# A two-layer decoder on one core: scores and maxima over 128 rows in the first slots, with new step tables

## The chip, the core and the metric

The kernel runs on one core of a Trainium2 chip. The core has TensorE (matmuls and transposes, which write PSUM), VectorE, ScalarE, GpSimd (GpSimd has little to do here) and SyncE, which issues the DMAs. All work is written by hand as one instruction stream for each engine; semaphores are the only link between them. The time is device microseconds of one execution of the whole program; the time of a kernel is the median of its runs.

## What is computed

Two sequences (`B=2`) of `S=512` tokens, `D=128` wide, pass through six blocks, each with a layer norm ahead and a residual behind:

```
x = x + self_attention(norm(x))            # block 0: 1 head of 128
x = x + cross_attention(norm(x), ctx)      # block 1: 16 heads of 8, 77 context keys, masked
x = x + experts(norm(x))                   # block 2: 8 experts, the best 2 of a token, 256 wide
x = x + retention(norm(x))                 # block 3: 16 heads of 8, decay mask, gated
x = x + cached_attention(norm(x), ctx)     # block 4: 16 heads of 8, 77 past + 512 new keys
x = x + sine_ffn(norm(x))                  # block 5: 512 wide, sine of the hidden, relu
```

What the change touches most is block 4:

```
k = concat([past_k, x @ wk.T]);  v = concat([past_v, x @ wv.T])
scores = q . k / sqrt(8)         # by head; no causal mask, invalid past keys at -1e30
out = softmax(scores) @ v        # then the output projection
```

## The kernel before, in words

**Tiling of block 4.** The 16 heads lie in 4 slots of 4 groups. A slot `s` of sequence `b` is unit `j = 4*b + s`, so j runs from 0 to 7; "slot 0" below is j = 0 and "slot 1" j = 1. `qst` holds the queries of a slot, 32 partitions for each group g: the 8 numbers of a head as halves of high and low parts. `kw[:, j % KR, g]` holds the keys of group g; it is filled by DMAs from the key stacks `kst`, and is zero in all partitions but the 32 of group g. `kbd` holds the 77 past keys in the same way. `rows_of(g)` gives the 64-partition half in which the group's 32 rows lie, and every score and maximum matmul contracts over that half alone. Two matmuls on different halves (groups g and g+2) are issued one behind the other.

**Maxima, scores, values.** For each slot the row maxima of the scores come first: queries on the partitions, 512 keys on the free axis, one TENSOR_REDUCE of VectorE for each tile (`Mn` for the new keys, `Mp` for the past). In slot 0 this is `max_tile`, a bank at a time (L574 past, L577 new: four chunks of queries by four groups); in the other slots `max_twin`, two groups in a pair of banks (L591 past, L596 new). The maxima of slot j+1 are issued between the scores of slot j, `MAX_PACE` 1.25 steps ahead. The scores themselves are keys by queries: `score_alone` (L610, one bank each) while maxima of slot 1 are due beside them, `score_tile` (L622, a pair of banks) elsewhere. ScalarE takes the exponentials (L1635 of one bank, L1638 of a pair), and `values` (L645) multiplies them with the values. Before the scores the maxima are transposed and stacked under the queries (L559).

**Order of the work.** Each engine's program is a set of generators `begin(l, b)`, `bulk(l, b)` and `end(l, b)` for block l and sequence b, each cut into steps by `yield`. `weave` runs them in pairs: while sequence 0 is in one unit, sequence 1 is in another, and `merge(counts, main, side)` (L410) takes `counts[k]` steps of the side stream behind step k of the main stream. The counts come from the table `ORDER`, one list for each engine and stage: "rise" is blocks 0 to 2 of sequence 0 against those of sequence 1, (2,1) to (4,1) are the units after that, and "close" is the end. Beside the step (4,0) run the maxima of slot 0 and the last part of the retention of sequence 1; beside "close" runs block 5 of sequence 0 with the last slots of sequence 1.

**Retention.** L950 and L954 to L956 are its scores on and off the diagonal; VectorE masks the diagonal ones (L1502) and ScalarE takes the absolute values and copies the others (L1848, L1853); L967 and L982/L985 are the far and near sums on TensorE.

**Matmuls without use.** `claim(pe, key, ring)` takes a PSUM tile; it waits until the tile's earlier holders are drained, and then issues `AWAKE[key]` matmuls of a constant tile `still` (L260) into it, whose result is overwritten. There are 67 in all, in front of tiles that the table names.

**Other lines.** L498 transposes the normed input, L503 is a projection in feature-major form (for block 5 the first layer), L508 one in token-major form, L519 and L520 make the stacks for queries and keys out of high and low parts (`expand`), L855 to L876 are self-attention, L896 to L910 the experts, L697 and L709 block 1's scores and values. L1110 of VectorE scales the normed input `xn`, with a power from GpSimd (L1889), and ScalarE's L1616 copies its transpose `xnT` from PSUM.

Of the kernel before, what the change touches and what calls it, by code (L numbers as in the profile page):

```python
# [80 lines left out]
def offsets(pairs):  # L81
    at, out = 0, {}
    for name, n in pairs:
# [16 lines left out]
    ("dve", "rise"): (  # L100
# [3 lines left out]
    ("dve", 2, 1): (5, 0, 0, 0, 4, 0, 0, 0, 2, 0, 0, 1, 1, 3, 0, 0, 1, 5),  # L104
    ("dve", 3, 0): (1, 0, 1, 2, 1, 0, 2, 1, 6, 0, 1, 1),
    ("dve", 3, 1): (0, 0, 0, 0, 0, 5, 1, 0, 0, 1, 3, 0, 13, 0, 3),
    ("dve", 4, 0): (2, 1, 0, 1, 2, 0, 0, 2, 0, 3, 1, 0, 0, 0, 3, 0, 1, 2, 0, 0, 0, 0, 1),
    ("dve", 4, 1): (
        0, 0, 0, 0, 0, 0, 2, 1, 0, 0, 0, 0, 0, 1, 0, 0, 2, 0, 0, 0, 0, 1, 0, 0, 0, 0, 1, 2, 1, 0, 1, 0, 0,
        0, 1, 0, 0, 0, 0, 0, 1),  # L110
    ("dve", "close"): (1, 0, 0, 0, 3, 0, 1, 0, 0, 0, 1, 2, 0, 0, 0, 0, 0, 6),
    ("act", "rise"): (
# [20 lines left out]
def decoder(nc, x, ctx_kd, lens, maskb, par, half, out):  # L133
# [3 lines left out]
    with stack:  # L137
# [62 lines left out]
        on, onT = Osb, qT  # L200
# [133 lines left out]
        def rows_of(g):  # L334

            return slice(64 * (g // 2), 64 * (g // 2) + 64)
# [150 lines left out]
        def _(pe):  # L487
# [74 lines left out]
            def max_tile(tag, j, c, g):  # L562

                b, s = j // SL, j % SL
# [10 lines left out]
                else:  # L575
                    r = rows_of(g)
# [1538 lines left out]
```

## Time and profile before

| | |
|---|---|
| median of 3 runs | 425.2 us (424.9 to 427.0) |
| the profiled execution | 424.15 us, of which the profile's span is 422.4 us |
| mean granted clock of TensorE | 0.983 |
| busy in the span | TensorE 377.4 us (89%), VectorE 282.1 (67%), ScalarE 241.4 (57%), GpSimd 38.7 (9%) |
| chain that ended last, by engine | TensorE 65%, VectorE 20%, ScalarE 10% |

Times in the rows are microseconds from the start of the span. PE is TensorE, PEld its loading of weights, DVE VectorE, ACT ScalarE. A row of a timeline has the start, the length, the engine, the line, the operation, `out<-in`, the shape (`64*128 64x512`: weights of 64 rows by 128 columns, data of 64 rows by 512) and the number of instructions; in brackets stands how long the engine waited before it and for whom. A mean of the whole span hides stages of different kinds: the first 170 us (blocks 0 to 2) are TensorE's, slots 0 and 1 of block 4 lie from about 247 to 290, and the last 125 us are scores and exponentials.

### The profile page before, as it was taken

To read this page: it belongs to the slowest core of one execution; us is meant where nothing else is said; L and a number is where in the kernel's file an instruction comes from. 1 tells how busy PE (TensorE), PEld (TensorE's weight loads), DVE (VectorE), ACT (ScalarE), POOL (GpSimd) and SP (SyncE) were. 2 spreads that over 40 slices of the span, in tenths; PEclk is the share of its full clock that TensorE was granted. 3 is DMA by queue.
4 is the path that set the end of the run, shared out by engine and by line. 5 is a ranking of instruction groups with operands and counts; after the bars stand their busy time and mean duration, and the time that the engine had idled before them with its cause. 6 is when DMAs were issued, how large, how long until landed. Compare 5 with 4: busy or idle time off the path is not lost.

```text
span 422.4 us, 7479 instructions
## 1 busy us (share of the span) xinstructions
PE 377.4 (89%) x2863; PEld 196.0 (46%) x2863; DVE 282.1 (67%) x627; ACT 241.4 (57%) x416; POOL 38.7 (9%) x39
## 2 busy tenths in 40 slices
PE   7978986899998999899997889787999999999887
PEld 3654633435785767656664434412232223222346
DVE  5466645843376653586469547799579999959376
ACT  1525564385324426375776554476777775687845
POOL 3940020000000100010001200021000000020020
PEclk9999999999999999999999989959999999999999
DMA  7900000000000000300100010000000000000001
GB/s 246 369 5 15 2 0 2 0 1 2 2 0 5 11 2 22 114 4 1 40 14 2 2 38 13 3 1 2 12 14 12 2 13 2 0 2 2 0 2 50
DMA packets 9143, 10.86 MB, mean 26 GB/s; under 512 B 3835, under 2 KB 8085, under 8 KB 8725
## 3 DMA queue, kind: packets, MB, share of 16 engines
q1 hardware_dynamic: 9109, 10.39, 7.6%
q8 instruction: 23, 0.38, 0.4%
q14 instruction: 11, 0.09, 0.1%
HBM read 7.45 MB, written 0.52 MB: 19 GB/s over the span
## 4 chain that ended last, share of the span: by engine, by line
PE 65%; DVE 20%; ACT 10%; issue 3%; POOL 0%; DVEq 0%; ACTq 0%
PE one L896 7%; PE one L645 6%; DVE Mn L1177 5%; PE one L503 4%; PE one L260 3%; PE pair L910 3%; PE one L610 3%; PE one L910 3%; PE one L967 2%; PE one L508 2%; PE one L519 2%; PE one L876 2%; PE pair L697 2%; DVE Mp L1177 2%; PE one L982 2%
## 5 line engine op out<-in xcount | busy, mean ns | idle before, releaser
L1635 ACT ACTIVATE big<-one 128x512 f32<-128x512 f32 (+1 forms) x112 | 59.2, 600 | 23.0 <-PE one L610 22.7
L1177 DVE TENSOR_REDUCE Mn<-pair 128x2 f32<-128x1024 f32 x56 | 66.3, 1218 | 5.0 <-PE pair L596 4.7
L645 PE MATMUL one<-big,vst 128*32 128x512 f32 (+1 forms) x320 | 44.4, 627 | 1.9 <-ACT PT L1616 1.6
L1889 POOL TENSOR_TENSOR rstd<-veps,neghalf 128x4 f32<-128x4 f32 x12 | 12.2, 1018 | 250.1 <-DVE veps L1104 250.1
L896 PEld LDWEIGHTS one<-params,big 128*128 128x128 f32 x256 | 30.5, 192 | 5.0 <-issue 4.6
L610 PE MATMUL one<-qst,kw 64*128 64x512 f16 x92 | 29.1, 403 | 3.8 <-ACT big L1635 1.9
L1502 DVE TENSOR_TENSOR big<-one,params 128x512 f32<-128x512 f32 x32 | 21.8, 688 | 16.0 <-PE one L950 15.6
L896 PE MATMUL one<-params,big 128*128 128x128 f32 x256 | 31.3, 276 | 0.0
L1487 DVE TENSOR_TENSOR big<-one,big 128x512 f32<-128x512 f32 x24 | 15.4, 685 | 19.3 <-PE one L929 19.3
L596 PE MATMUL pair<-kw,qst 64*128 64x512 f16 x112 | 25.7, 398 | 2.3 <-DVE Mn L1177 1.5
L1848 ACT ACTIVATE big<-big 128x512 f32<-128x512 f32 x32 | 20.1, 628 | 11.2 <-DVE big L1502 11.0
L1853 ACT ACTIVATE Aoff<-pair 128x768 f32<-128x768 f32 x24 | 19.3, 804 | 12.1 <-PE one L967 12.0
L1638 ACT ACTIVATE big<-pair 128x1024 f32<-128x1024 f32 (+1 forms) x24 | 23.0, 1022 | 5.0 <-PE pair L622 4.7
L1660 ACT ACTIVATE big<-pair 77x512 f32<-77x512 f32 x32 | 18.1, 590 | 10.0 <-PE pair L697 9.7
L503 PE MATMUL one<-xnT,params 128*128 128x512 f32 x38 | 18.8, 614 | 3.6 <-ACT xnT L1616 3.6
L1616 ACT ACTIVATE xnT<-one 128x512 f32<-128x512 f32 x11 | 6.6, 598 | 26.8 <-PE one L498 26.8
L1110 DVE TENSOR_SCALAR xn<-X,mv,rstd 128x128 f32<-128x128 f32 x48 | 13.4, 343 | 8.7 <-POOL rstd L1889 8.6
L610 PEld LDWEIGHTS one<-qst,kw 64*128 64x128 f16 x92 | 7.0, 94 | 26.0 <-issue 9.2
L260 PE MATMUL one<-still 128*128 128x512 f16 x56 | 15.4, 418 | 3.2 <-DVE lo L1137 1.6
L954 PE MATMUL pair<-qst,kw 128*128 128x384 f16 x32 | 11.0, 343 | 7.3 <-ACT Aoff L1853 6.7
L1832 ACT ACTIVATE big<-pair,params 128x512 f32<-128x512 f32 x17 | 11.4, 684 | 10.3 <-DVE big L1487 9.2
L910 PE MATMUL pair<-xnT,params 128*128 128x512 f32 x34 | 17.0, 597 | 0.0
(319 smaller groups left out, 773.8 us busy)
## 6 DMA issues: line engine op xcount, KB each, us to landing
kw<-kst SPq DMA_DIRECT2D x64, 32.0 KB, 1.8
params<-par_dram SPq DMA_DIRECT2D x1, 1408.0 KB, 13.9
params<-par_dram SPq DMA_DIRECT2D x1, 1116.0 KB, 9.3
params<-par_dram SPq DMA_DIRECT2D x1, 1024.0 KB, 11.1
params<-par_dram SPq DMA_DIRECT2D x1, 904.0 KB, 6.7
halves<-half_dram SPq DMA_DIRECT2D x1, 800.0 KB, 7.8
params<-par_dram SPq DMA_DIRECT2D x1, 526.0 KB, 14.7
X<-x_dram SPq DMA_DIRECT2D x2, 256.0 KB, 3.0
```

The lines of the kernel that those rows point to most:

```text
L260: pe.matmul(t.ap, still[:, 0:128], still[:, :], start=True, stop=True)
L503: pe.matmul(t.ap[:, 0:n], w, xnT[:, b] if rhs is None else rhs, start=True, stop=True).then_inc(t.filled, 1)
L596: mm = pe.matmul(t.wide[:, i], qst[r, b, s, c * 128:(c + 1) * 128], kw[r, j % KR, g], start=True, stop=True)
L610: pe.matmul(t.ap[0:nk], keys, qst[r, b, s], start=True, stop=True).then_inc(t.filled, 1)
L645: mm = pe.matmul(t.ap[32 * g:32 * g + 32], window(vst[0:nk, b, k], 4 * g + s), big[0:nk, 2 * buf + g // 2], start=first, stop=last)
L896: mm = pe.matmul(y.ap[:, c * 128:(c + 1) * 128], big[:, buf, c * 128:(c + 1) * 128], par_of("c_w2")[:, (2 * e + hf) * 128:(2 * e + hf + 1) ...
L910: pe.matmul(t.ap, w, xnT[:, b], start=True, stop=True).then_inc(t.filled, 1)
L1177: v.tensor_reduce(dst, src, AX.X, ALU.max).then_inc(t.drained, 1)
L1502: v.tensor_tensor(big[:, diagonal(n)].rearrange("p (c q) -> p c q", c=NC), t.ap.rearrange("p (c q) -> p c q", c=NC), par_of("d_tri").unsqu ...
L1635: a.activation(big[0:nk, 2 * buf + i], t.ap[0:nk], ACT.Exp, scale=SCALE).then_inc(t.drained, 1)
L1638: a.activation(big[0:nk, 2 * buf:2 * buf + 2], t.wide[0:nk], ACT.Exp, scale=SCALE).then_inc(t.drained, 1)
L1848: a.activation(big[:, 8 + diagonal(n)], big[:, diagonal(n)], ACT.Abs).then_inc(absd_ready, 1)
```

## The change

It has three parts.

1. **Rows.** `rows_of(g, whole)` can return all 128 partitions. `max_tile` now always asks for them, `max_twin` for j = 1 (`j <= WHOLE`, `WHOLE = 1`; j = 0 has no twins), `score_alone` for j = 0. Since `kw` and `kbd` are zero outside group g's rows, the sums are the same. `score_tile` keeps 64 rows, and so do all later slots.
2. **Matmuls without use.** Two of `("kv", 0, 0)`, two of `("mT", "b", 3)`, one of `("mT", "b", 7)` and one of `("onT", "b", 1)` go. Two more stand at the start (`("xT", 0, 0)`, 24 for 22), one more at `("xT", 4, 1)` and three more at `("onT", "e", 1)`. The sum stays at 67.
3. **Order.** All tables of TensorE, VectorE and ScalarE are new.

The diff, of whose tables two lines of TensorE's stand for the rest:

```diff
@@ ORDER
-    ("pe", 4, 0): (4, 0, 1, 0, 0, 3, 0, 0, 0, 2, 0, 0, 0, 0, 3, 0, 2, 1, 0, 0, 2),
+    ("pe", 4, 0): (4, 0, 0, 0, 2, 0, 1, 0, 0, 0, 2, 0, 0, 0, 4, 0, 1, 2, 0, 0, 2),
...
-    ("pe", "close"): (10, 0, 0, 0, 0, 0, 0, 1, 0, 0, 0, 0, 1, 3),
+    ("pe", "close"): (0, 0, 0, 0, 2, 0, 0, 0, 9, 0, 0, 0, 0, 3),
...
 AWAKE = {
-    ("kv", 0, 0): 2, ("mT", "b", 3): 2, ("mT", "b", 5): 5, ("mT", "b", 7): 1, ("onT", "b", 1): 1, ("onT",
-    "e", 1): 4, ("ov", "b", 3): 4, ("stq", "b", 1, 0): 1, ("xT", 0, 0): 22, ("xT", 0, 1): 4, ("xT", 4, 1):
-    2, ("xT", 5, 1): 19
+    ("mT", "b", 5): 5, ("onT", "e", 1): 7, ("ov", "b", 3): 4, ("stq", "b", 1, 0): 1, ("xT", 0, 0): 24,
+    ("xT", 0, 1): 4, ("xT", 4, 1): 3, ("xT", 5, 1): 19
 }
...
-        def rows_of(g):
+        WHOLE = 1
-            return slice(64 * (g // 2), 64 * (g // 2) + 64)
+        def rows_of(g, whole=False):
+
+            return slice(0, 128) if whole else slice(64 * (g // 2), 64 * (g // 2) + 64)
...
@@ max_tile
-                    r = rows_of(g)
+                    r = rows_of(g, True)
@@ max_twin
-                        r = rows_of(g)
+                        r = rows_of(g, j <= WHOLE)
@@ score_alone
-                    r = rows_of(g)
+                    r = rows_of(g, j < WHOLE)
```

In the changed kernel every line behind `rows_of` has a number two higher (L577 is L579).

**Where the order moves: the maxima of slot 0 against the retention.** TensorE, stages (3,1) and (4,0), before. L577 and L574 are maxima, `L950` to `L956` the scores of a retention slot.

```order
L508 MATMUL one<-params,xnT 128x128 x4
L577 MATMUL one<-kw,qst 128x512 x4
L574 MATMUL one<-kbd,qst 128x308
L577 MATMUL one<-kw,qst 128x512 x3
L950 MATMUL one<-qst,kw 128x128 x4
L954 MATMUL pair<-qst,kw 128x384
L955 MATMUL pair<-qst,kw 128x128
L956 MATMUL pair<-qst,kw 128x256
L950 MATMUL one<-qst,kw 128x128 x4
```

And after:

```order
L510 MATMUL one<-params,xnT 128x128 x4
L579 MATMUL one<-kw,qst 128x512 x4
L576 MATMUL one<-kbd,qst 128x308
L579 MATMUL one<-kw,qst 128x512
L952 MATMUL one<-qst,kw 128x128 x4
L956 MATMUL pair<-qst,kw 128x384
L957 MATMUL pair<-qst,kw 128x128
L958 MATMUL pair<-qst,kw 128x256
L579 MATMUL one<-kw,qst 128x512 x2
L952 MATMUL one<-qst,kw 128x128 x4
```

A retention slot's scores used to stand behind all maxima of the bank group; now they stand between the first and the last three of them. The far sums (L967) and the near sums behind them move up in the same way.

**The feed-forward matmuls of sequence 0.** TensorE near the end, stages (4,1) and "close", before. L503 is the first layer of block 5, L622 a pair of scores of block 4 of sequence 1, L645 its values, L498 the transposes of block 5's input.

```order
L498 MATMUL one<-params,xn 128x128 x4
L622 MATMUL pair<-qst,kw 128x512 x2
L645 MATMUL one<-big,vst 32x512 x4
L622 MATMUL pair<-qst,kw 128x512 x4
L645 MATMUL one<-big,vst 32x512 x4
L503 MATMUL one<-xnT,params 128x512 x3
L622 MATMUL pair<-qst,kw 128x512 x4
L645 MATMUL one<-big,vst 32x512 x4
L503 MATMUL one<-xnT,params 128x512
L622 MATMUL pair<-qst,kbd 77x512 x2
```

And after:

```order
L500 MATMUL one<-params,xn 128x128 x4
L624 MATMUL pair<-qst,kw 128x512 x2
L647 MATMUL one<-big,vst 32x512 x4
L505 MATMUL one<-xnT,params 128x512
L624 MATMUL pair<-qst,kw 128x512 x2
L505 MATMUL one<-xnT,params 128x512
L624 MATMUL pair<-qst,kw 128x512 x2
L647 MATMUL one<-big,vst 32x512 x4
L624 MATMUL pair<-qst,kw 128x512 x4
L647 MATMUL one<-big,vst 32x512 x4
L624 MATMUL pair<-qst,kbd 77x512 x2
L561 MATMUL one<-halves,Mx 128x128 x4
L505 MATMUL one<-xnT,params 128x512
```

Three of the four first-layer matmuls stood in a row and the fourth a little later; now there are two pairs of scores or more between any two.

**The rise, behind the stacks of block 1.** TensorE, sequence 0's context maxima (L574) against the scores of self-attention of sequence 1 (L855), before:

```order
L520 MATMUL one<-lo,halves 128x512
L855 MATMUL pair<-kT,qT 128x512 x2
L574 MATMUL one<-kbd,qst 128x308 x2
L855 MATMUL one<-kT,qT 128x512
L855 MATMUL pair<-kT,qT 128x512
L574 MATMUL one<-kbd,qst 128x308 x2
L861 MATMUL pair<-params,big 128x128 x4
L574 MATMUL one<-kbd,qst 128x308 x3
```

And after:

```order
L522 MATMUL one<-lo,halves 128x512
L576 MATMUL one<-kbd,qst 128x308
L857 MATMUL pair<-kT,qT 128x512
L576 MATMUL one<-kbd,qst 128x308
L857 MATMUL pair<-kT,qT 128x512
L857 MATMUL one<-kT,qT 128x512
L857 MATMUL pair<-kT,qT 128x512
L576 MATMUL one<-kbd,qst 128x308 x3
L863 MATMUL pair<-params,big 128x128 x4
L576 MATMUL one<-kbd,qst 128x308 x2
```

The first context maximum, which needs `kbd`, stands ahead of the scores of sequence 1 and no longer behind two of them. Further up, the four matmuls without use and the transposes of sequence 1's first input (L498) stood behind the output projection of sequence 0 (L508 of `Osb`) and now stand ahead of it.

On VectorE, masks of the retention's diagonals (L1502) now lie between the maxima of slot 0, one of them ahead of the scaling of the normed input of (4,0). On ScalarE, one absolute value and one copy of off-diagonal scores (L1848, L1853) stand ahead of the copy of the transposed input of (4,0) and no longer behind it.

## Rows read from the trace of the kernel before

**Rows 1.** The page's 40 slices: granted clock of TensorE, in tenths.

```profile
PEclk9999999999999999999999989959999999999999
```

**Rows 2.** Windows: busy PE, PEld, DVE, ACT, POOL; PEclk, DMA, GB/s.

```profile
270.00:280.00 10.00, 7.33 (x33) 1.42 (x28) 9.69 (x18) 9.24 (x15) 1.27 (x1) 0.74 0.01 2
280.00:290.00 10.00, 8.78 (x51) 1.90 (x50) 9.79 (x23) 5.38 (x10) 2.32 (x3) 0.75 0.01 2
```

**Rows 3.** Windows around the two falls of the clock, same columns.

```profile
247.50:250.90 3.40, 2.50 (x10) 0.70 (x8) 2.77 (x5) 1.30 (x3) 0.00 (x0) 0.99 0.17 46
250.90:254.30 3.40, 3.32 (x20) 1.85 (x23) 3.18 (x6) 0.63 (x1) 0.00 (x0) 0.50 0.11 29
...
271.40:274.80 3.40, 2.54 (x13) 0.73 (x17) 3.30 (x5) 3.38 (x7) 0.00 (x0) 0.99 0.01 2
274.80:285.00 10.20, 9.12 (x38) 1.53 (x34) 9.99 (x20) 7.66 (x13) 2.37 (x3) 0.50 0.00 1
```

**Rows 4.** Timeline of TensorE, waits before each fall, one at 70.

```profile
70.23 0.39 PE L260 MATMUL one<-still 128*128 128x512 f16 x1 [1.57 <-DVE lo L1137]
...
250.67 0.99 PE L577 MATMUL one<-kw,qst 64*128 64x512 f16 x2 [0.21 <-DVE Mn L1163]
...
253.96 0.66 PE L967 MATMUL one<-Aoff,params 128*32 128x384 f32 x3
...
272.05 1.36 PE L610 MATMUL one<-qst,kw 64*128 64x512 f16 x3 [1.38 <-ACT big L1635]
```

**Rows 5.** Timeline of VectorE, its waits in 255 to 267.

```profile
255.95 0.69 DVE L1163 TENSOR_REDUCE Mn<-one 128x1 f32<-128x512 f32 x1 [1.83 <-PE one L577]
...
260.38 0.69 DVE L1502 TENSOR_TENSOR big<-one,params 128x512 f32<-128x512 f32 x1 [0.37 <-PE one L950]
...
266.43 0.69 DVE L1163 TENSOR_REDUCE Mn<-one 128x1 f32<-128x512 f32 x1 [2.19 <-PE one L577]
```

**Rows 6.** Timeline of ScalarE and TensorE, 377 to 386.

```profile
377.25 1.94 ACT L1638 ACTIVATE big<-pair 128x1024 f32<-128x1024 f32 x2 [0.26 <-PE pair L622]
...
378.36 2.84 PE L503 MATMUL one<-xnT,params 128*128 128x512 f32 x6
...
381.63 1.94 ACT L1638 ACTIVATE big<-pair 128x1024 f32<-128x1024 f32 x2 [2.44 <-PE pair L622]
...
384.24 1.93 ACT L1638 ACTIVATE big<-pair 77x1024 f32<-77x1024 f32 x2 [0.67 <-PE pair L622]
```

**Rows 7.** Timeline of TensorE: 128-row matmuls, 64-row pairs at either clock.

```profile
241.50 0.38 PE L520 MATMUL one<-lo,halves 128*128 128x512 f16 x1
...
241.72 0.38 PE L519 MATMUL one<-hi,halves 128*128 128x512 f16 x1
...
269.86 0.38 PE L596 MATMUL pair<-kw,qst 64*128 64x512 f16 x2
...
278.90 0.61 PE L596 MATMUL pair<-kw,qst 64*128 64x512 f16 x2 [0.32 <-DVE Mn L1177]
```

**Rows 8.** Timeline of VectorE and ScalarE, 234 to 251.

```profile
235.25 1.11 DVE L1110 TENSOR_SCALAR xn<-X,mv,rstd 128x128 f32<-128x128 f32 x4 [1.19 <-POOL rstd L1889]
...
238.08 0.60 ACT L1616 ACTIVATE xnT<-one 128x512 f32<-128x512 f32 x1 [2.64 <-PE one L498]
...
241.77 0.80 ACT L1853 ACTIVATE Aoff<-pair 128x768 f32<-128x768 f32 x1
...
242.98 2.42 ACT L1616 ACTIVATE kst<-one,params 128x512 f16<-128x512 f32 x4
...
248.12 2.48 DVE L1163 TENSOR_REDUCE Mn<-one 128x1 f32<-128x512 f32 x4 [6.05 <-PE one L577]
```

**Rows 9.** Timeline of TensorE in the rise.

```profile
26.29 1.98 PE L503 MATMUL pair<-xnT,params 128*128 128x512 f32 x4 [0.69 <-ACT xnT L1616]
...
37.49 0.29 PEld L574 LDWEIGHTS one<-kbd,qst 128*128 128x128 f16 x2 [0.48 <-DMA kbd<-kctx]
```

**Rows 10.** Timeline of TensorE, transposes and projection near the end.

```profile
400.76 0.33 PE L1038 MATMUL pair<-params,Osb 128*128 128x128 f32 x1 [0.16 <-DVE Osb L1534]
```

More of the change, by code:

```diff
@@ L90 @@
     ("pe", "rise"): (
[9 rows of a table removed]
-    ("dve", "rise"): (
[3 rows of a table removed]
[L104 to L107, printed above, removed]
[10 rows of a table added]
+    ("dve", "rise"): (
[3 rows of a table added]
+    ("dve", 2, 1): (5, 1, 2, 0, 0, 2, 0, 0, 0, 0, 1, 0, 0, 5, 1, 0, 2),
+    ("dve", 3, 0): (1, 0, 1, 0, 2, 0, 0, 10, 0, 0, 2, 1),
+    ("dve", 3, 1): (0, 0, 0, 0, 0, 4, 0, 2, 1, 0, 2, 3, 10, 1, 2),
@@ L108 @@
+    ("dve", 4, 0): (2, 1, 0, 1, 1, 1, 0, 1, 0, 2, 0, 1, 0, 1, 3, 1, 1, 0, 2, 0, 0, 1),
     ("dve", 4, 1): (
-        0, 0, 0, 0, 0, 0, 2, 1, 0, 0, 0, 0, 0, 1, 0, 0, 2, 0, 0, 0, 0, 1, 0, 0, 0, 0, 1, 2, 1, 0, 1, 0, 0,
-        0, 1, 0, 0, 0, 0, 0, 1),
-    ("dve", "close"): (1, 0, 0, 0, 3, 0, 1, 0, 0, 0, 1, 2, 0, 0, 0, 0, 0, 6),
+        0, 0, 0, 0, 0, 0, 2, 1, 0, 0, 0, 0, 0, 1, 0, 0, 0, 0, 1, 0, 0, 2, 0, 0, 1, 2, 0, 0, 1, 1, 0, 0, 0,
+        0, 0, 0, 2),
+    ("dve", "close"): (1, 0, 0, 0, 0, 3, 0, 0, 0, 0, 1, 2, 1, 0, 0, 0, 0, 6),
@@ L112 @@
     ("act", "rise"): (
[3 rows of a table removed]
-    ("act", 2, 1): (0, 0, 1, 2, 0, 0, 0, 0, 0, 0, 0, 0, 7, 0, 0, 0, 1, 1),
-    ("act", 3, 0): (1, 2, 2, 0, 1, 0, 1, 10, 2, 4, 0, 1),
-    ("act", 3, 1): (4, 0, 0, 0, 0, 2, 1, 0, 3, 1, 3, 0, 15, 1, 0, 1, 2),
-    ("act", 4, 0): (1, 0, 1, 0, 4, 0, 0, 0, 0, 5, 0, 0, 0, 0, 3, 0, 3, 3, 0, 0, 3),
[3 rows of a table added]
+    ("act", 2, 1): (0, 1, 0, 0, 1, 0, 0, 1, 1, 0, 0, 2, 3, 0, 0, 1, 0, 1),
+    ("act", 3, 0): (1, 0, 0, 3, 4, 0, 0, 9, 5, 1, 0, 1),
+    ("act", 3, 1): (4, 0, 0, 0, 0, 1, 0, 1, 1, 4, 0, 3, 13, 1, 0, 3, 2),
@@ L120 @@
+    ("act", 4, 0): (1, 0, 0, 0, 4, 0, 0, 0, 2, 0, 0, 2, 0, 2, 3, 0, 1, 5, 0, 0, 3),
     ("act", 4, 1): (
-        0, 0, 0, 0, 0, 0, 1, 3, 0, 0, 0, 1, 0, 1, 1, 0, 0, 0, 0, 0, 0, 0, 1, 0, 0, 0, 0, 0, 0, 0, 1, 1, 0,
-        0, 0, 1, 0, 0, 1, 0, 1),
-    ("act", "close"): (5, 1, 1, 0, 0, 2, 2, 0, 0, 0, 1, 2, 3, 0, 0, 1),
+        0, 0, 0, 1, 1, 0, 0, 0, 2, 0, 0, 0, 0, 0, 3, 1, 0, 0, 0, 0, 0, 0, 0, 0, 0, 0, 1, 0, 0, 0, 1, 0, 0,
+        0, 2, 0, 0, 0, 0, 0, 2),
+    ("act", "close"): (3, 2, 0, 0, 0, 3, 0, 0, 1, 0, 2, 1, 6),
```

27 rows, old and new, of the table ORDER are left out of this document.

## The prediction

> **What bounds the kernel now.** I read the slices of the page first [rows 1]: the granted clock of TensorE is full except in the 24th and the 27th. The windows of ten microseconds [rows 2] show VectorE at 9.7 and 9.8 of 10 us from 270 to 290, so there it is the bound and not TensorE. Windows fitted to the two falls [rows 3] show the clock at its lower level (0.50, that is 1.2 of 2.4 GHz) from 250.9 to 254.3 and from 274.8 to 285.0: 3.4 and 10.2 us. Ahead of each, TensorE was busy 2.50 and 2.54 of 3.40 us, and what it did is in [rows 4]: matmuls that contract over 64 partitions (64*128), with gaps of 0.2 us before the first fall and one of 1.38 us before the second. A gap of 1.57 us at 70.2, in a place whose matmuls have 128 rows, is followed by no fall. The two largest costs outside the clock are waits: VectorE's, while the far and near sums of the retention hold TensorE [rows 5], and ScalarE's, while a burst of feed-forward matmuls holds it [rows 6].
>
> **The change part by part.**
>
> *128 rows instead of 64.* Two 64-row matmuls on opposite halves of the array run side by side: a pair at full clock is one row of 0.38 us, at the low clock 0.61 us [rows 7]. Two 128-row matmuls of 512 columns start 0.22 us apart (241.50 and 241.72, [rows 7]). So each pair costs 0.22 us more of TensorE at full clock, and about 0.43 at half. Slot 0 has 20 score matmuls (4 key tiles of the window and the past one, by 4 groups), the maxima of slot 1 have 16 (the past ones had 128 rows already): 18 pairs x 0.22 = 4.0 us. The 16 maxima of slot 0 go one bank at a time at VectorE's pace of 0.6 us each and cost nothing: the reduction of the previous one covers them. The 4.0 us lie in 268 to 291. There VectorE is idle 0.5 us in 20, and TensorE is busy 16.1 in 20 [rows 2] with 9.1 of them at half clock [rows 3], so some 11.5 at full clock. 11.5 + 4.0 stays under VectorE's 19.5: hidden as long as the clock is full; without that cover they cost 4.0 to 7.9.
> The Trainium skill, "TensorEngine Tiling (Array Packing)", Overview, holds that a contraction over 64 or fewer should be tiled in rows, for up to twice the rate; this speaks against the edit, and the pairs of the trace agree with it. It would set the price at the same 4 us, if TensorE were the bound there.
>
> *What the clock gives.* If the first fall goes, the two retention scores and the far sums behind 251 run at full rate: the 3.3 us busy in low clock [rows 3] shrink by at most 1.65, of which I put 1.1 (the part from the retention scores on) before VectorE's wait at 255.95. I count this in the next item. The second fall lies wholly in VectorE's stretch, so I take 0 for it (bounds 0 and -0.2, VectorE's idle time in it).
>
> *The maxima of slot 0 and the last retention diagonals, 248 to 267.* VectorE does the same work in both kernels (16 maxima of 512 columns, 3 of the past, 4 diagonals and one absolute value). It waits 1.83 us at 255.95, 0.37 at 260.38 and 2.19 at 266.43 [rows 5], 4.4 us in all, each time for TensorE. Now the diagonals stand between the maxima. The far sums start after the second retention group, at about 252.8 instead of 253.96 [rows 4], and run at full clock 1.5 us; VectorE has a diagonal and waits 0.75 us. The short wait goes, since both diagonals are there when it comes to them. The last wait stays at about 2.0: all four near sums (1.7 us) and a far sum still stand in a row ahead of the last maximum of that bank. So 4.4 becomes 2.75: **-1.7 us** (bounds -2.6 and -0.5, the latter with the clock still low).
>
> *Order before that, 225 to 248.* VectorE puts a diagonal into the 1.19 us in which it waited for GpSimd's power, and ScalarE does one diagonal and one block of absolute values ahead of the transposed input instead of behind it: it sat idle 2.64 us there, and the two cost 1.2 (from 241.77 to 242.98) [rows 8]. The evacuations of the key stacks, which began at 242.98 and are followed by the first maximum at 248.12 (VectorE idle 6.05 before it), then start about 1 us earlier. **-1.0** (bounds -1.3 and 0).
>
> *The feed-forward matmuls of sequence 0, 376 to 387.* ScalarE's exponentials (1.94 us for two) are the chain from 370 to 396. It starves 0.26, 2.44 and 0.67 us [rows 6], 3.4 in all, since three feed-forward matmuls (0.86 each in two passes, 2.6 in all) stand in a row, and a fourth a little later. Now each stands alone between two pairs of scores. Walking it: the first comes ahead of the scores for the exponentials behind 377.25, ScalarE then waits 1.1 for its scores, then 0.3 and 0.1. So 3.4 becomes 1.5: **-1.9** (bounds -2.4 and -1.0). VectorE's wrapping steps behind them start 1.5 us earlier and stay ahead of the output copies.
>
> *The rise, 0 to 62.* Two more matmuls without use at the start, at 0.22 each at full clock [rows 7]: +0.43, since the first transposes come right behind them. The four of sequence 1 and its transposes move ahead of the projection of sequence 0, under VectorE's scaling of 1.1 us: sequence 1's input matmuls, at 26.29 [rows 9], can start near 24.7, and sequence 0's next ones about 0.9 us earlier. But then the first context maximum stands ahead of sequence 1's scores. It needs a DMA that landed at 37.5 [rows 9], behind 1.7 us of scores; now it would land near 36.6, and nothing covers it, so TensorE stands 1.5 us, and the scores of sequence 1 and all behind them with it. Two matmuls without use fewer (-0.43) and a projection put behind one more score are left. **-0.4** (bounds -1.3 and +1.1).
>
> *Other matmuls without use.* Four fewer at 86, 113 and 166: 0 to -0.9 at 0.22 each; I take **-0.4**, since TensorE has its own work in a row at 113 and 166, but waits for others around 86. One more at 293: **+0.2**. Three more at 399 [rows 10]: 0.65 us of TensorE, but the last of the transposes behind them waited for VectorE until 400.76 anyway: **+0.1** (bounds 0 and 0.65). The other reorderings between 62 and 235 have TensorE's same work in another order: 0, bounds 0.8 either way.
>
> **Sum:** -1.7 - 1.0 - 1.9 - 0.4 - 0.4 + 0.2 + 0.1 = -5.1 us. The profiled execution took 424.15 (span 422.4 and 1.75 around it), so 419.0 for it; it was 1.05 under the median of 425.2, so 420.1 for the median.
>
> **The rivals.**
> 1. *The clock doesn't care for rows* and falls as before. For it: the falls came in the only places that have short gaps between reductions as well. Against it: the 1.57 us gap at 70.2. The first fall gives 1.1 back. In the second, 9 of the 18 pairs come at half clock, 3.9 us, less the 1.1 that TensorE idled in it [rows 3]: 2.8. -5.1 + 3.9 = -1.2: 424.0.
> The Trainium skill, "TensorE: Matmul & The Clock Gate", Why this matters for your kernels, names gaps without matmuls as what lowers the clock, and no rows; by that rule the change would leave both falls, which is this rival. The trace goes against it in the gaps of 0.2 us before the first fall.
> 2. *A new fall* where six matmuls without use are gone, likeliest near 53 to 60, where TensorE waits several times. A stretch like the first, 3.4 us, costs 1.7 at most: 421.8; a longer one with the kbd wait of the rise, 3 to 4: 423.8.
> 3. *The gains are given back* at the next wait: the retention's end and the exponentials move earlier, but something in between (kw's transfers, batch 1's stacks from 295 on) has its own time. Half the sum: 422.6.
> 4. *Slower:* the clock is low through all of slot 0. At half clock TensorE was busy 9.1 of 10.2 us; over 20 us that is 17.8, with 18 pairs x 0.43 = 7.7 more 25.5 against VectorE's 20: +5.5. The first fall stays, +1.1, and the low clock runs on for 5 us into the stretch from 290, where TensorE is the bound: +2.5. -5.1 + 9.1 = +4.0: 429.2. It decides from the point at which the second low stretch is some 17 us instead of 10.2, since TensorE then has more than VectorE.
>
> **Chances.** Forecast 0.55 (417.5 to 422), rival 1 0.12, rival 2 0.12, rival 3 0.14, rival 4 0.07. The range must take the forecast with its bounds and rivals 1 to 3: 416.8 to 424.4. A change under 0.5% (2.1 us) can't be told from none here: faster means under 423.1. The forecast, half of rival 3 and rather more than half of rival 2 are faster, 0.72; rival 1 and the rest 0.20; rival 4 0.08.
>
> **What the profile would show.** Granted clock 1.00 in 245 to 285; scores and maxima of slots 0 and 1 as 128*128, pairs 0.22 us longer. VectorE's idle time in the maxima of slot 0 under 3 us, with no wait of 1.8. ScalarE's waits for scores in the last 50 us at most 1.1 each, and the chain near the end mostly exponentials. A DMA wait of TensorE for kbd near 36. The forecast is wrong if VectorE is not near 97% busy in slot 0, if the clock falls elsewhere, or if the wait at kbd costs the rise more than its 0.9.

## The result and the profile after

| | before | after |
|---|---|---|
| median | 426.12 us (6 runs, 424.9 to 427.0) | 423.02 us (6 runs, 420.3 to 424.87) |
| ratio after to before | | 0.9934, 95% interval 0.991 to 0.9959 |
| profiled execution (span) | 424.15 (422.4) | 422.46 (420.7) |
| mean granted clock of it | 0.983 | 0.995 |

The change is faster by 0.7%, 3.1 us, where 1.2% and 5.1 us had been forecast (from 425.2, the median of the three runs known then): the right sign and 0.6 of the size, with the time inside the range. Each execution also lists its mean granted clock, and the six of the changed kernel are 422.46 (0.995), 423.72 (0.987), 422.21 (0.996), 423.58 (0.987), 424.87 (0.984) and 420.30 (1.0). The one that had the full clock throughout took 420.3, next to the 420.1 predicted; the others had low stretches. This became the main question of the study.

The page of the changed kernel, granted clock in 40 slices (answers to [rows 1]):

```profile
PEclk9999999999999899999999999999999999999999
```

The two falls at 250 and 275 are gone, and there is a new one in the 14th slice, where before there was none. Windows of one microsecond of the changed kernel (columns as in [rows 2]) find it:

```profile
134.00:135.00 1.00, 0.46 (x8) 0.33 (x8) 0.70 (x3) 0.97 (x3) 0.00 (x0) 1.00 0.00 0
135.00:136.00 1.00, 0.00 (x0) 0.00 (x0) 0.97 (x2) 0.00 (x0) 0.00 (x0) 1.00 0.07 16
136.00:137.00 1.00, 0.83 (x2) 0.40 (x3) 0.97 (x3) 0.00 (x0) 0.00 (x0) 0.77 0.24 39
137.00:138.00 1.00, 1.00 (x3) 0.38 (x2) 1.00 (x3) 0.00 (x0) 0.00 (x0) 0.50 0.11 19
```

And the kernel before at the same work, which stood 1.1 us earlier there:

```profile
133.00:134.00 1.00, 0.46 (x8) 0.33 (x8) 0.80 (x3) 0.87 (x2) 0.00 (x0) 1.00 0.00 0
134.00:135.00 1.00, 0.00 (x0) 0.00 (x0) 0.97 (x2) 0.00 (x0) 0.00 (x0) 1.00 0.09 21
135.00:136.00 1.00, 0.93 (x3) 0.59 (x4) 0.52 (x2) 0.00 (x0) 0.00 (x0) 1.00 0.10 15
```

Both have the same idle microsecond (0.00 of 1.00 us busy), and behind it another clock.

To find where the rest went, I set the starts of the same VectorE and ScalarE instructions in both traces side by side (after minus before, worked out from the timelines):

| work that starts at (before, us) | after minus before | what lies between |
|---|---|---|
| 11.3, first copy of an input projection | +1.28 | matmuls without use at the start |
| 27.5, sequence 1's first projection | -0.95 | its transposes moved ahead |
| 39.2, sequence 1's exponentials | +1.50 | context maximum waits for its DMA |
| 57 to 97 | +1.24 | the rise gives nothing in the end |
| 134.3, ahead of the new fall | +1.10 | |
| 146, behind it | +2.79 | the low clock, 1.7 |
| 205.2 | +2.72 | |
| 216 to 228 | +1.63 | stack and retention matmuls, reordered |
| 240 | +1.03 | |
| 248.12, first maximum of slot 0 | -0.13 | ScalarE's copies of the key stacks (242.98) start earlier |
| 266 to 275 | -1.23 | maxima of slot 0 |
| 300 to 375 | -1.47 | |
| 381 to 384, wrapping of the first two feed-forward pieces | -3.08 | the spread feed-forward matmuls |
| 388 and to the end | -1.69 | and what they give back |

Three of these lines need their rows. TensorE's timeline in the rise, changed kernel:

```profile
37.30 0.30 PE L576 MATMUL one<-kbd,qst 128*128 128x308 f16 x1 [1.34 <-DMA kbd<-kctx]
```

This is the wait for `kbd` that the prediction expected, 1.34 us of it. In [rows 9] the weights of the same matmul waited 0.48 for the DMA, behind scores that TensorE had been busy with. VectorE's timeline in the maxima of slot 0, changed kernel (answers to [rows 5]):

```profile
254.63 0.69 DVE L1165 TENSOR_REDUCE Mn<-one 128x1 f32<-128x512 f32 x1 [0.78 <-PE one L579]
...
257.87 0.69 DVE L1504 TENSOR_TENSOR big<-one,params 128x512 f32<-128x512 f32 x1 [0.37 <-PE one L952]
...
265.20 0.69 DVE L1165 TENSOR_REDUCE Mn<-one 128x1 f32<-128x512 f32 x1 [2.20 <-PE one L579]
```

4.4 us of waits became 3.35: the first shrank from 1.83 to 0.78 as worked out (0.75), but the second, which was to go, stayed at 0.37, and the third is 2.20 where 2.0 was expected. That gained 1.05 us and not 1.7. ScalarE's timeline near the end, changed kernel (answers to [rows 6]):

```profile
376.84 1.02 ACT L1640 ACTIVATE big<-pair 128x1024 f32<-128x1024 f32 x1 [1.32 <-PE pair L624]
378.22 1.02 ACT L1640 ACTIVATE big<-pair 128x1024 f32<-128x1024 f32 x1 [0.35 <-PE pair L624]
379.53 2.84 ACT L1640 ACTIVATE big<-pair 128x1024 f32<-128x1024 f32 x3 [0.29 <-PE pair L624]
382.71 1.02 ACT L1640 ACTIVATE big<-pair 77x1024 f32<-77x1024 f32 x1 [0.33 <-PE pair L624]
384.02 3.97 ACT L1640 ACTIVATE big<-pair 128x1024 f32<-128x1024 f32 x4 [0.30 <-PE pair L624]
```

Its one wait of 2.44 is gone, but it starves 0.3 before nearly every group, down to 390: 3.1 us with those behind these rows, against 3.4 before.

### The profile page after: what moved, and what is told of

Read it like the earlier page. It is cut to its first block, busy times and chain, and to the rows that moved or that the text cites. A ratio compares the mean times of both kernels' runs of the same rounds, so it can differ in the third digit from the quotient of the medians.

```text
span 420.7 us, 7480 instructions
## 1 busy us (share of the span) xinstructions
PE 376.6 (90%) x2863; PEld 197.0 (47%) x2863; DVE 281.0 (67%) x627; ACT 241.4 (57%) x416; POOL 39.1 (9%) x39
## 4 chain that ended last, share of the span: by engine, by line
PE 68%; DVE 19%; ACT 8%; issue 3%; POOL 0%; SPq 0%; DMA 0%; DVEq 0%; ACTq 0%; POOLq 0%
PE one L898 7%; PE one L647 7%; DVE Mn L1179 6%; PE one L505 4%; PE pair L912 4%; PE one L260 3%; PE one L912 3%; PE one L612 3%; PE one L510 2%; PE one L969 2%; PE one L878 2%; PE one L984 2%; PE one L521 2%; DVE Mp L1179 2%; PE pair L699 2%
## 5 line engine op out<-in xcount | busy, mean ns | idle before, releaser
L647 PE MATMUL one<-big,vst 128*32 128x512 f32 (+1 forms) x320 | 42.6, 605 | 1.9 <-ACT PT L1618 1.6
L612 PE MATMUL one<-qst,kw 64*128 64x512 f16 (+1 forms) x92 | 28.1, 382 | 3.9 <-ACT big L1637 1.9
L598 PE MATMUL pair<-kw,qst 64*128 64x512 f16 (+1 forms) x112 | 25.6, 381 | 2.6 <-DVE Mn L1179 1.9
L912 PE MATMUL pair<-xnT,params 128*128 128x512 f32 x34 | 18.6, 648 | 0.0
L612 PEld LDWEIGHTS one<-qst,kw 64*128 64x128 f16 (+1 forms) x92 | 6.9, 93 | 24.6 <-issue 7.2
L1618 ACT ACTIVATE PT<-one 128x512 f32<-128x512 f32 x21 | 12.5, 595 | 8.2 <-PE one L987 5.0
```

What stands on the lines that cost most here:

```text
L598: mm = pe.matmul(t.wide[:, i], qst[r, b, s, c * 128:(c + 1) * 128], kw[r, j % KR, g], start=True, stop=True)
L612: pe.matmul(t.ap[0:nk], keys, qst[r, b, s], start=True, stop=True).then_inc(t.filled, 1)
L647: mm = pe.matmul(t.ap[32 * g:32 * g + 32], window(vst[0:nk, b, k], 4 * g + s), big[0:nk, 2 * buf + g // 2], start=first, stop=last)
L912: pe.matmul(t.ap, w, xnT[:, b], start=True, stop=True).then_inc(t.filled, 1)
```

## The experiments

Fourteen kernels ran. Unless an experiment says otherwise its time is the median of 6 to 12 runs, and the ratio is to the runs of the kernel before on the same chip (its medians there: 426.35, 426.32, 425.36 and 425.33).

**1. The rows alone, both ways.** First the changed kernel with 64 rows everywhere:

```diff
-                    r = rows_of(g, True)
+                    r = rows_of(g)
-                        r = rows_of(g, j <= WHOLE)
+                        r = rows_of(g)
-                    r = rows_of(g, j < WHOLE)
+                    r = rows_of(g)
```

> The changed kernel with all scores and maxima of block 4 back to 64 rows; the new tables and matmuls without use stay. Theory (the rows keep the clock): the granted clock falls again in the maxima of slot 0 near 250 and in the scores of slot 0 near 275, for some 3 and 10 us. The second lies beside VectorE, so the time is 0.5 to 1.5 us above the changed kernel's 423.0: about 424.0. Rival (the new order alone took the falls away, or they come and go from execution to execution): no fall in 245 to 290 and 422.7 to 423.1, since TensorE has 4.0 us less work beside a busy VectorE.

Measured: 424.30, ratio 0.9957 (0.9937 to 0.9978). Both falls are back, 3.4 and 6.8 us long (10.2 for the second in the kernel before), and none of the twelve mean clocks is above 0.988. Windows of this kernel:

```profile
250.00:254.00 4.00, 2.98 (x18) 1.37 (x19) 4.00 (x8) 0.63 (x1) 0.00 (x0) 0.93 0.16 43
254.00:258.00 4.00, 3.96 (x30) 1.37 (x28) 1.60 (x3) 0.83 (x2) 0.00 (x0) 0.65 0.02 4
...
274.00:278.00 4.00, 3.90 (x17) 0.73 (x16) 3.93 (x8) 3.95 (x8) 1.27 (x1) 0.50 0.00 0
```

Then the kernel before with the 128 rows and nothing else, that is the diff of `rows_of` and its three callers under the old tables and the old `AWAKE`.

> The kernel before with the 128 rows alone; tables and matmuls without use as before. Theory (the rows keep the clock): no fall in 245 to 290, and TensorE's wait behind the far sums shrinks: 1.1 us under the kernel before, about 425.0. Rival (rows don't matter): the two falls stand where they were, half the 18 longer pairs come at the low clock, and the time is 0 to 2.8 us above the kernel before.

Measured: 425.22, ratio 0.9975 (0.995 to 1.0). The theory had said 425.0 here and 424.0 for the kernel with 64 rows. No fall between 245 and 290; windows of this kernel:

```profile
254.00:258.00 4.00, 3.56 (x41) 1.61 (x38) 3.19 (x7) 2.17 (x4) 0.00 (x0) 1.00 0.05 13
...
274.00:278.00 4.00, 3.16 (x18) 0.84 (x16) 3.86 (x9) 3.95 (x6) 1.27 (x1) 1.00 0.00 0
```

So the rows alone are worth 1.1 us under the old order and 1.3 under the new by the medians, the median clock going from 0.980 to 0.995 and from 0.983 to 0.991. By the times alone this is at the edge of what can be told: the first interval ends at 1.0, and that of the second kernel overlaps with the changed kernel's. The traces place it. Set side by side as in the table above, the kernel with 128 rows gains 1.2 us on the kernel before between 253 and 256 and nothing at the second fall; the changed kernel gains 1.6 us on the one with 64 rows between 253 and 255, and 0.3 by 280. These steps lie where the clock fell, so what the 128 rows give, they give through the clock.

**2. The start.** 22 matmuls without use at the start, not 24.

```diff
-    ("xT", 0, 0): 24
+    ("xT", 0, 0): 22
```

> The changed kernel with 22 instead of 24 matmuls without use at the start. The first copy of the input projection came at 12.59 us after and at 11.31 before, 1.28 later. Theory: 0.43 of it are the two matmuls, 0.85 is the clock, which rose 1.7 us later in that one execution and does so whatever the kernel: 0.4 under the changed kernel, 422.6. Rival: the two matmuls themselves cost all of the 1.28: 421.7.

Measured: 423.40, ratio 0.9924 (0.9897 to 0.995), no difference from the changed kernel that these runs can tell. Its clocks were lower (median 0.987), and at like clocks (0.996, 0.987, 0.984) it is about as fast or faster, by up to 0.9. The start itself varies from execution to execution. TensorE's timeline of three kernels, the first two with 22, the third with 24:

```profile
1.45 6.34 PE L257 MATMUL one<-still 128*128 128x512 f16 x22 [1.45 <-DVE still L1094]
```
```profile
1.45 7.85 PE L257 MATMUL one<-still 128*128 128x512 f16 x22 [1.45 <-DVE still L1094]
```
```profile
1.45 7.99 PE L260 MATMUL one<-still 128*128 128x512 f16 x24 [1.45 <-DVE still L1094]
```

(They are g_64_still, g_after and the changed kernel.) The same 22 took from 6.34 to 7.85 us, since the clock rises from its lower level sooner or later. The column PEclk reads 1.00 ahead of this rise, too; it is seen in the number of matmuls that fit into half a microsecond. Two windows of the changed kernel:

```profile
6.00:6.50 0.50, 0.50 (x2) 0.15 (x1) 0.47 (x6) 0.00 (x0) 0.21 (x1) 1.00 0.67 254
...
7.50:8.00 0.50, 0.50 (x5) 0.20 (x3) 0.40 (x2) 0.00 (x0) 0.06 (x1) 1.00 1.02 325
```

In the changed kernel's profile the clock rose 1.7 us later than in that of before. So of the +1.28 in the table above, 0.43 is the two matmuls and 0.85 the execution.

**3. Work without use in a wait.** Four matmuls without use, issued in the wait of TensorE at 135 (`GAP_SEQ` is 1, the sequence that has it).

```diff
+                opened_sb = claim(pe, ("sb", 0, b), ring[b]) if b == GAP_SEQ else None
                 ready(("sT", b))
...
-                    t = claim(pe, ("sb", e, b), ring[b])
+                    t = opened_sb if (e == 0 and b == GAP_SEQ) else claim(pe, ("sb", e, b), ring[b])
+    AWAKE: ('sb', 0, 1): 4
```

> The changed kernel with four more matmuls without use, of sequence 1's experts, in the 1.29 us in which TensorE waits for VectorE's scores at 134.9 to 136.2. In the profiled execution the clock fell to 0.50 behind this wait, from 136.2 to 139.9, and cost 1.7 us; before, the same matmuls and waits stood there at full clock. Theory (the wait is what lets the clock fall there, in some executions): the fall goes, and since they fit into the wait, the median is 0.8 to 1.7 us lower, 421.3 to 422.2, with a mean clock over 0.99 in nearly all runs. Rival (falls come at random and anywhere): 423.0, and clocks spread from 0.984 to 1.0 as before.

Measured: 422.05, ratio 0.9891 (0.9866 to 0.9916), all six clocks at 0.992 or more and no fall at 136. In its profile there was a fall at 77 to 84 instead. Next the same was done at 70, too, where the gap of 1.57 us of [rows 4] stands:

```diff
+                held = claim(pe, ("stq", "b", 1, 0), ring[b]) if (tag, which, b, slots[0]) == ("b", 0, 1, 0) else None
...
+    AWAKE: ('stq', 'b', 1, 0): 6      # was 1
```

> The changed kernel with matmuls without use in two waits of TensorE: four in the 1.29 us at 135 (sequence 1's experts), as in the run before that gave 422.05, and six instead of one in the 1.57 us at 70 to 71.5 (first query stack of block 1 of sequence 1), issued ahead of the wait instead of behind it. Theory: the falls at 76 to 84 go as that at 136 did; all mean clocks at 0.995 or more, and the time 1 us less again: 420.8 to 421.3. Rival (other waits between 72 and 77, of 0.2 to 0.4 us each, are what counts): clocks stay at 0.987 to 1.0, about 422.0.

Measured: 420.81, ratio 0.9883 (0.9861 to 0.9904); four of six runs at clock 1.0, two at 0.992. TensorE's timeline there, of this kernel:

```profile
69.77 1.46 PE L257 MATMUL one<-still 128*128 128x512 f16 x6
71.50 0.39 PE L519 MATMUL one<-hi,halves 128*128 128x512 f16 x1 [0.28 <-DVE lo L1139]
```

The two fillings are not worth the same. Over the profiles of all kernels of this study, the clock fell at 136 in five of the eight without the filling there, and in none of the eight with it. At 76 it fell in four of nine without the filling at 70 and in three of seven with it, each time for 6.8 us or more. So the wait of 1.29 us at 135 is shown as a cause, and that of 1.57 at 70 is not; the shorter waits of 0.2 to 0.4 us from 72 to 77 are left, and filling them was not tried. The count has a weakness: four of the five falls at 136 came with the new list of matmuls without use, and six of the eight kernels with the filling have the old one. The cleanest pair is the kernel before with 128 rows and the same with both fillings (g_before, below): the two traces differ by a constant up to 134 and by 1.7 us less behind it, the fall that is gone. Neither filling costs anything that can be seen: in this pair, and between the changed kernel and a_two_gaps, the difference stays the same across 70.

What goes with the fall at 76 is the start. Of the ten kernels that begin with 22 matmuls without use, it fell in the four in whose profiles these took 6.34 to 6.54 us, and in none of the six in which they took 6.68 to 7.85; of the six that begin with 24, in the three with 6.71 to 7.33 us and in none of the three with 7.99 to 8.32. Filled or not, the wait at 70 makes no difference in this. Where the clock rises early, up to 1.3 us are saved at the start and 2.3 lost at 76 (by the traces of g_after and g_max0_only). Why the two hang together no run shows.

**4. The list of matmuls without use.** The changed kernel with `AWAKE` of the kernel before.

> The changed kernel with the matmuls without use of the kernel before (two, two, one and one put back; two, one and three taken away). The low stretches of the clock at 76 to 84 (6.8 us, in two of the five profiles so far) and at 136 (3.4 us) are places where TensorE waits 1.57 and 1.29 us. Theory (the falls hang on those waits, and the matmuls that the change takes away don't stand in them): the same falls in some executions, mean clocks of 0.984 to 1.0 with a median near 0.991, 422.6 to 423.4. Rival (the matmuls taken away held the clock up): median clock 0.995 or more and 421.5 to 422.2.

Measured: 421.61, ratio 0.9898 (0.9867 to 0.9929), median clock 0.995: the rival's numbers. But the clock isn't the whole of it. Set side by side, this kernel's trace is 3.1 us ahead of the changed kernel's, of which 1.3 are the start (fewer matmuls and an early clock), 1.6 the missing fall at 136, 0.2 the one matmul at 293, and nothing the three at 399. With both waits filled, and the clock at 1.0 in the runs that are compared, the old list is worth 0.9 (419.8 against 420.7, three runs of g_after and four of a_two_gaps, whose times don't overlap); some 0.7 of it are the matmuls at the start, at 293 and at 399, and the rest can't be placed. By the ratios of all runs the two are the same (0.989 and 0.9883), since g_after had the lower clocks. The new list therefore costs time at one clock; whether it also moves the clock can't be told from six runs. Nor do the fillings show a gain in the median under the old list: this kernel has none and g_after has both, at 0.9898 and 0.989.

**5. The feed-forward matmuls in a row again:** tables (4,1) and close of the kernel before, on three engines, of which one line:

```diff
-    ("pe", "close"): (0, 0, 0, 0, 2, 0, 0, 0, 9, 0, 0, 0, 0, 3),
+    ("pe", "close"): (10, 0, 0, 0, 0, 0, 0, 1, 0, 0, 0, 0, 1, 3),
```

> The changed kernel with the tables of the stages (4,1) and close of the kernel before, on all three engines: the three feed-forward matmuls of sequence 0 stand in a row again. My prediction gave the spread 1.9 us. Theory now: in 372 to 396 TensorE is as full as ScalarE (9.9 and 10.0 of 10 us busy), so each feed-forward matmul costs the chain some 0.5 us wherever it stands; before and after, ScalarE's waits there add up to 3.4 and 3.1 us. Expected: 0.2 us above the changed kernel's 423.0 at the same mean clock, no difference that can be measured. Rival (the prediction's): 1.9 above, 424.9.

Measured: 422.76, ratio 0.993 (0.9899 to 0.9961): no difference by the medians. At like clocks (1.0, 0.996, 0.988, 0.984) it is 0.3 to 0.6 above the changed kernel, and the two traces differ by 0.26 us more behind 390 than ahead of 376; g_before and g_after give the same 0.26 there. The prediction's 1.9 us are refuted, the 0.2 expected here are borne out. What the prediction had missed is in the windows of the kernel before:

```profile
370.00:380.00 10.00, 9.90 (x68) 2.93 (x61) 5.65 (x26) 8.76 (x10) 2.11 (x2) 1.00 0.01 2
380.00:390.00 10.00, 9.61 (x60) 2.31 (x59) 9.59 (x17) 7.64 (x8) 0.00 (x0) 1.00 0.01 2
```

and of the one after:

```profile
370.00:380.00 10.00, 9.90 (x62) 2.59 (x66) 7.69 (x23) 7.97 (x9) 1.74 (x2) 1.00 0.00 1
380.00:390.00 10.00, 10.00 (x69) 2.61 (x61) 7.57 (x13) 8.98 (x10) 0.00 (x0) 1.00 0.01 2
```

TensorE is full or nearly so in both, 9.61 of 10 us and more. ScalarE's waits are only where TensorE's lack of time shows.

**6. The tables (3,1) and (4,0) of the kernel before** in the changed one.

```diff
-    ("pe", 4, 0): (4, 0, 0, 0, 2, 0, 1, 0, 0, 0, 2, 0, 0, 0, 4, 0, 1, 2, 0, 0, 2),
+    ("pe", 4, 0): (4, 0, 1, 0, 0, 3, 0, 0, 0, 2, 0, 0, 0, 0, 3, 0, 2, 1, 0, 0, 2),
```

> The changed kernel with the tables of the stages (3,1) and (4,0) of the kernel before, on all three engines; 128 rows and the rest stay. Between the two traces the first maximum of slot 0 gained 1.63 us on the copies at 226, and the last of slot 0 1.1 more. Theory: both are the order's, and the full clock alone gives less than half of the 1.1: 2.0 to 2.7 us above the changed kernel at the same mean clock, about 425.4. Rival (the clock gave the second gain by itself): 1.6 above, 424.6. Rival (the order gives nothing): 423.0.

Measured: 425.65, ratio 0.9976 (0.9954 to 0.9999), 2.6 above the changed kernel; but its clocks are a little lower (median 0.988), and at like clocks (0.996, 0.988 and 0.984) it is 1.0, 2.1 and 0.7 above. The order's part is real and smaller than the 2.0 to 2.7 expected, or at the lower end of it.

Its profile has something else: a fall at 280.5 us, in slot 0 of block 4, though this kernel has the 128 rows. Windows ahead of it and behind it:

```profile
277.10:280.50 3.40, 1.25 (x8) 0.42 (x6) 3.30 (x6) 3.36 (x7) 0.64 (x1) 1.00 0.01 2
280.50:283.90 3.40, 3.40 (x14) 0.73 (x12) 3.13 (x4) 1.49 (x3) 0.00 (x0) 0.51 0.00 0
```

TensorE had been busy 1.25 of 3.40 us, with waits of 1.14 and 0.54. So 128 rows make a fall rarer and don't rule it out; the kernel before with 128 rows was busy 1.71 us in the same stretch and had none.

**7. The tables one by one at full clock.** Experiment 3 gave a kernel whose clock is at 1.0 in most runs, in which small differences can be read. All four have 128 rows, the old `AWAKE` and both waits filled; g_after has the new tables, g_before the old ones, the other two the new ones with those of the rise, or of (2,1) and (3,0), from before.

> The changed kernel with the matmuls without use of the kernel before, and with those of the run with two filled waits (four at 135, six instead of one at 70). Theory: the old ones give 0.65 at the same clock (0.43 at the start, 0.2 at 293), the filled waits keep the clock at 0.995 or more, and the two gains add up: 1.2 under the run with two filled waits, some 419.4 to 420.2. Rival (the run with the old ones was lucky in its clock, and they give nothing): 420.8.

> The same edits under all tables of the kernel before (128 rows, old matmuls without use, two filled waits): against g_after it shows the order alone, with the clock quiet in both. Theory: the order is worth 2.9 at the same clock (milestones: 1.1 in 205 to 212, 1.8 in 226 to 248, 0.2 to 0.6 in slot 0 beyond what the clock gave, nothing in the rise and in 376 to 396): 422.3 to 423.0. Rival (the prediction's items: 0.8 in the rise, 1.0, 0.6 and 1.9): 4.3 above g_after, about 424.

> g_after with the table of the rise of the kernel before on all three engines. Theory: what sequence 1's earlier inputs gain (2.2 us by 28) is lost again at the context maximum that waits for its DMA at 37: no difference, within 0.3 of g_after. Rival (the prediction's): 0.8 above it.

> g_after with the tables of the stages (2,1) and (3,0) of the kernel before on all three engines. The prediction put them at 0; between the two traces 1.1 us went in 205 to 212, in (3,1), and nothing that stays in (2,1) and (3,0). Theory: within 0.3 of g_after. Rival (the stages before feed what follows, and the 1.1 in 205 to 212 is prepared there): 1.0 above it.

| | median, all runs | ratio (95% interval) | runs at clock 1.0, their median |
|---|---|---|---|
| g_after | 420.75 | 0.989 (0.986 to 0.9921) | 3, 419.81 |
| g_before | 425.78 | 0.9995 (0.997 to 1.002) | 4, 423.06 |
| g_rise_old | 419.98 | 0.9884 (0.9851 to 0.9917) | 4, 419.74 |
| g_mid_old | 421.41 | 0.9906 (0.9883 to 0.993) | 4, 421.24 |

By the last column the whole new order is worth 3.2 us, the rise nothing, (2,1) with (3,0) 1.4 (1.1 by the traces, between 205 and 212), and 1.8 are left; 0.2 to 0.3 of them are the end (experiment 5), so some 1.6 are (3,1) with (4,0). The medians of all runs are 420.75, not the 419.4 to 420.2 expected, and for g_before 425.78, not 422.3 to 423.0: only three of six and four of twelve runs kept the full clock. Where (2,1) and (3,0) pay can be read from windows of g_mid_old:

```profile
190.00:200.00 10.00, 9.84 (x104) 6.42 (x103) 7.24 (x11) 5.24 (x9) 0.61 (x1) 1.00 0.00 1
200.00:210.00 10.00, 9.28 (x105) 5.29 (x103) 5.01 (x10) 8.07 (x16) 0.00 (x0) 1.00 0.15 41
```

and of g_after:

```profile
190.00:200.00 10.00, 10.00 (x104) 6.60 (x102) 6.82 (x11) 5.25 (x9) 0.81 (x1) 1.00 0.00 1
200.00:210.00 10.00, 9.96 (x107) 5.62 (x107) 5.24 (x11) 7.94 (x15) 0.00 (x0) 1.00 0.14 36
```

TensorE's idle time in these 20 us goes from 0.88 to 0.04. The same 9.84 and 9.28 stand in the kernel before.

**8. Rows or work.** A 128-row matmul differs from a 64-row one in its rows, and two of them also in TensorE's time, since 64-row pairs run side by side. This kernel is g_after with 64 rows everywhere and 26 more matmuls without use between them:

```diff
+    AWAKE: ("mx", "e", 0, c, 1 and 3): 1, ("twin", 1, c, 0 and 1): 1, ("sc", "e", 0, k, 0 and 1, 1): 1
```

> g_after with 64 rows in all scores and maxima of block 4, and one matmul without use (128 rows, 512 columns) for each two maxima of slot 0, each pair of maxima of slot 1 and each two scores of slot 0: 26 more, so that TensorE is at least as busy as with 128 rows. Theory A (TensorE's work in time is what holds the clock): no fall in 245 to 290, and 419.8 to 421 at a mean clock as g_after's (0.998). Theory B (the 64-row matmuls themselves lower it): falls near 250 and 275 as with 64 rows alone, mean clock 0.98 to 0.987, 423 to 425.

Measured: 424.20, ratio 0.9954 (0.9919 to 0.9989). On the clock theory A is right: no fall between 245 and 290, four of ten runs at 1.0 throughout. Its windows:

```profile
254.00:258.00 4.00, 3.77 (x55) 2.18 (x58) 3.20 (x6) 2.52 (x5) 0.00 (x0) 1.00 0.00 0
...
274.00:278.00 4.00, 3.59 (x20) 0.95 (x19) 3.90 (x6) 3.96 (x7) 1.26 (x1) 1.00 0.02 4
...
282.00:286.00 4.00, 4.00 (x23) 1.05 (x23) 3.11 (x3) 1.89 (x4) 0.00 (x0) 1.00 0.00 0
```

On the time it missed by 3: TensorE is now full (4.00) and VectorE is not (3.11), so this filling is longer than the cover. The 64-row matmuls don't lower the clock as such. With work in TensorE's idle time around them it stayed up, and with 128 rows it fell behind idle time (experiment 6): the idle time is what counts, though not every such stretch brings a fall.

Last, g_after with 128 rows in the maxima of slot 0 alone:

```diff
-                        r = rows_of(g, j <= WHOLE)
+                        r = rows_of(g)
-                    r = rows_of(g, j < WHOLE)
+                    r = rows_of(g)
```

> g_after with 128 rows in the maxima of slot 0 alone; the scores of slot 0 and the maxima of slot 1 have 64 again. Theory: the fall near 250 stays away and that near 275 returns, 7 to 10 us long, beside a busy VectorE: median clock some 0.01 lower than g_after's, time within 0.7 of g_after's 420.75. Rival (the two falls hang together): no fall, clock as g_after's.

Measured: 419.73 (four runs), ratio 0.9848 (0.9803 to 0.9893), the lowest median of all. The second fall came back, 3.4 us long in its profile where 7 to 10 had been expected, and cost nothing: its trace and g_after's keep their difference across it. (The 6.8 us of the kernel with 64 rows everywhere cost 0.3 there.) Its windows:

```profile
268.00:272.00 4.00, 2.42 (x15) 0.62 (x10) 3.86 (x8) 3.90 (x7) 0.00 (x0) 0.88 0.01 2
272.00:276.00 4.00, 3.39 (x18) 0.54 (x15) 3.93 (x8) 3.94 (x6) 1.27 (x1) 0.70 0.00 0
```

VectorE is 3.9 of 4 us busy in either. Four runs don't separate it from g_after; the claim is only that the other 18 pairs can stay at 64 rows.

## Why the prediction was right in part and wrong in part, point by point

- **The rows and the clock**: right in what happened, half right in why. The falls hung on the 64-row places, the second lay beside VectorE and was worth nothing or next to it (0.3 at most), and its 18 longer pairs are hidden. "1.1 before VectorE's wait" met 1.1 and 1.3 in the medians, 1.2 and 1.6 in the traces. Rival 1 falls for these two places. But what counts is TensorE's idle time and not the rows (experiments 6 and 8), so the rule that I set aside under rival 1 holds in kind. The Trainium skill, "TensorE: Matmul & The Clock Gate", Why this matters for your kernels, names gaps without matmuls; the runs with filled waits agree, the fall at 136 gone behind four matmuls in a wait of 1.29 us. The gaps that it warns of are longer than any wait ahead of these falls, and there the traces decide.
- **"A gap of 1.57 us at 70.2 is followed by no fall"**: true of one execution, and no evidence. In four other profiles the clock fell at 76, after the same gap. I read a sample as a property.
- **Rival 2, a new fall**, at 0.12: the profiled execution looks like it, but it is not shown as the change's. The fall was not where the removed matmuls had stood (53 to 60) but at 136, with 1.7 us, just what a stretch of 3.4 costs, and the old tables with the old list had it there, too, in the profile of the kernel with 128 rows alone.
- **Maxima of slot 0, -1.7, and 225 to 248, -1.0**: the sum came out and its two terms did not, which is luck. The traces gave 1.1 and 1.8 there, together 2.9 for 2.7. In the maxima the short wait did not go. Ahead of them ScalarE's copies of the key stacks started 1.06 us earlier against the work before, as worked out; another 0.6 had been gained by 240, which I had given no price. By the runs it is some 1.6 for the order and 1.1 to 1.3 for the clock.
- **The feed-forward matmuls, -1.9: the step that failed.** It measured 0 in the medians and 0.26 in the traces. I took ScalarE for the bound since it had the visible waits, and didn't set TensorE's 9.90 and 9.61 of 10 beside it. Spreading work that the full engine must do anyway moves its waits and hardly shortens them: 3.4 us became 3.1, not 1.5.
- **The rise, -0.4**: the gain and the `kbd` wait were both seen and priced, but the order came out at 0 (g_rise_old): the wait took back everything. (The 0.8 in the expectation of that run had the two removed matmuls in it, which it did not put back.)
- **Other reorderings 62 to 235, 0: put at nothing without a look at each engine's idle time.** Measured -1.4 in (2,1) and (3,0), beyond my bound of 0.8 (-1.1 by the traces). TensorE is the bound there, and 0.84 us of its idle time in 190 to 210 went. "The same work in another order" says nothing on an engine that still has idle time to lose.
- **Matmuls without use**: +0.43 - 0.43 - 0.4 + 0.2 + 0.1, that is -0.1, expected; +0.9 measured at full clock. The two at the start and the one at 293 cost what was worked out, the removed ones gave nothing that shows.

The sum by the runs: order -3.2, new list +0.9, clock -1.1 to -1.3, in all -3.4 to -3.6, against -3.1 measured. The forecast's -5.1 becomes this by +1.7 for the feed-forward matmuls, +0.4 for the rise, +1.0 for the list, -1.4 for (2,1) and (3,0), and 0 to -0.2 for slot 0 and what lies ahead of it. And it supposed a changed kernel without any fall, which one of its six executions is. The low stretches elsewhere, at 76 and at 136, come with the old order and the old list as well (136 in the kernel with 128 rows alone, 76 in g_rise_old, which has the old table of the rise), and most of the mean clocks of the kernel before, down to 0.972, are lower than the two falls of its profile make them (0.983); in that one profile the others could not be seen.

## What to carry to other kernels

Before a wait of one engine is counted as a gain, look at how full the engine is that it waits for: if that one is nearly full, here 96 to 99%, moving the work moves the wait. A granted clock in one profile is one draw; list the mean clock of every run beside its time and compare like with like, and read differences of 1 us from the executions that kept the full clock.

## What the runs showed of the hardware

- Executions of one kernel on one chip differ in granted clock with the same instructions: the kernel before had means from 0.972 to 0.987 in 23 runs, its times from 427.8 down to 424.3 with them; at one clock they lie within 1.2 us. At 76 the fall goes with a start at which the clock rose early (experiment 3); why it falls behind a wait in one execution and not in the next is otherwise open.
- The low stretches of the clock inside the work were 3.4, 6.8 or 10.2 us long in all profiles, wherever they began. One of 3.4 us cost 1.7 us at 136, where TensorE was the bound, and nothing at 271, where VectorE was.
- At the start the clock rose some 4.2 to 7.5 us into the span; 22 matmuls without use took from 6.34 to 7.85 us in ten kernels, which alone moves what follows by 1.5 us.
